# Phi of linear attention moved from VectorE to ScalarE and GpSimd in a macaron block

## The chip, the cores and the metric

The kernel runs on one core of one Trainium2 chip. The metric is device microseconds of one execution. TensorE (PE in the rows; PEld is its weight load), VectorE (DVE), ScalarE (ACT), GpSimd (POOL) and SyncE (SP, which issues most DMAs) each run their own instruction stream and meet only at semaphores.

## The reference

`x` is 2048 tokens of 128 numbers, float32.

```python
x = x + 0.5 * ffn(layernorm(x))            # 8 experts, top 2, gelu, 128 -> 512 -> 128
x = x + attn(layernorm(x))
x = x + 0.5 * ffn(layernorm(x))            # the same weights again

# attn, 16 heads of 8
phi = lambda y: elu(y) + 1.0               # = max(y, 0) + exp(min(y, 0))
q, k, v = phi(split(x @ Wq.T + bq)), phi(split(x @ Wk.T + bk)), split(x @ Wv.T + bv)
numer = einsum('bhnd,bhnde->bhne', q, cumsum(einsum('bhnd,bhne->bhnde', k, v), axis=2))
denom = einsum('bhnd,bhnd->bhn', q, cumsum(k, axis=2))
return merge(numer / (denom + 1e-6)) @ Wo.T + bo
```

## The kernel before

The 2048 tokens are 16 tiles of 128 tokens. There are three stages: a first expert stage (gate, routing, 39 slots of 128 rows gathered by GpSimd, two layers, rows scattered back, and a combine), the attention, and a second expert stage of the same shape. Each stage needs the whole of the one before it for its routing or its running sums. The change lies in the attention stage alone, about 156 to 249 us of the profiled execution.

Attention goes tile by tile, in the loop `attn`, written out at both ends and otherwise a hardware loop over pairs of tiles; every engine has its own copy of the loop, with its order written by hand. Buffers of a tile are double, by `r = i % 2`; the PSUM bank of the projection, `qkv_bank`, is single. For tile i:

- ScalarE normalizes it (`xa`, L565), copies its transpose (`xaT`, L572); TensorE projects it into `qkv_bank` (`project`, L1106 and L1108).
- `pre` on ScalarE: `neg` = relu(-y) of q and k (L575), `v` into `vx` (L578), later `expo` = exp(-neg) (L583). Between them from the third pair on stands the copy `xnT` of a finished tile (L559).
- `phi` on VectorE (L805): one instruction, `qk` = max(qkv_bank, 0) + expo, 128x256. It also gives `qkv_bank` back to TensorE, which waits for it in `project`.
- `outer` on GpSimd (L438): the outer products `kv` of k and v, 128x1024.
- TensorE turns q (L1126), then sums `kv` and k over the tile's tokens (L1131, L1133, L1135, into `prefix_bank`), turns the previous tile's `merged` (L1113), multiplies q with the running state (L1146), projects the previous tile's output (`out_proj`, L1117 and L1118), projects tile i + 2, and adds tile i to the state (L1151).
- VectorE: `prod` = prefix times q (L868), `local` its sums (L872), `nd` (L876), the residual of the previous tile into `x` (L897), the state, its statistics (L901), `merged` (L891).
- ScalarE's `post` copies the turned `merged` (`mT`, L588), on which L1117 waits.

Beside this, finished tiles are normalized for the second expert stage. `ln3_moments` on GpSimd, after every even tile's `outer` from tile 4 on, makes scale and shift of two tiles by nine small instructions (L447 to L460); ScalarE's `norm_3` (`xn_ring`, L554) waits for the last of them. In ScalarE's order of a tile, `norm_3` stands after the copy `qT` and ahead of `post` and of `pre` of tile i + 2.

At the start, `phi` of tile 0 stands on VectorE inside `combine` of the first expert stage, ahead of the sums into `x` (L818) of the last two tiles, whose statistics then go through `variance` (ends with L660) and through GpSimd's root (L416), which stands on GpSimd between `outer` of tile 0 and `outer` of tile 1.

Of the kernel before, what the change touches and what calls it, by code (L numbers as in the profile page):

```python
# [22 lines left out]
ALU = mybir.AluOpType  # L23
ACT = mybir.ActivationFunctionType
AX = mybir.AxisListType

P = 128
# [3 lines left out]
def at_least(eng, sem, value):  # L31

    if isinstance(value, int) and value <= 0:
        return
    eng.wait_ge(sem, value)


def macaron_kernel(nc, x_d, Wq, bq, Wk, bk, Wv, bv, Wo, bo, Wg, W1b, W2, b2, out_d):
# [4 lines left out]
    NT = T // P  # L43
# [17 lines left out]
    with ExitStack() as ctx:  # L61
        def sb(name, shape, dt=F32):
            return ctx.enter_context(nc.sbuf_tensor(name, shape, dt))
# [117 lines left out]
        expo = sb("expo", [P, 2, 2 * P])  # L181
        qk = sb("qk", [P, 2, 2 * P])
# [42 lines left out]
        y_ps, y_sb = map(sem, ("y_ps", "y_sb"))  # L225
        y_loaded = [[sem(f"y_loaded{k}_{c}") for c in range(NC)] for k in range(TOPK)]
        xa_sb, xa_ps, xaT_sb, qkv_ps = map(sem, ("xa_sb", "xa_ps", "xaT_sb", "qkv_ps"))
        neg_sb, exp_sb, v_sb, phi_sb = map(sem, ("neg_sb", "exp_sb", "v_sb", "phi_sb"))
        qT_ps, qT_sb, kv_sb, prefix_ps = map(sem, ("qT_ps", "qT_sb", "kv_sb", "prefix_ps"))
        state_ps, state_sb = map(sem, ("state_ps", "state_sb"))  # L230
        prod_sb, local_sb, nd_sb, den_sb, rden_sb = map(sem, ("prod_sb", "local_sb", "nd_sb", "den_sb", "rden_sb"))
# [28 lines left out]
        qkv_bank = banks[:, 4, 0:QD]  # L260
# [74 lines left out]
        def _(pool):  # L335
            g = nc.gpsimd
# [92 lines left out]
            add_first(0)  # L429

            def outer(i, r):
                pool.wait_ge(phi_sb, i + 1)
                pool.wait_ge(v_sb, i + 1)
                at_least(pool, prefix_ps, i - 1)
                k4 = qk[:, r, P:2 * P].rearrange("p (h d) -> p h d", h=H).unsqueeze(1).to_broadcast([P, DH, H, DH])
                v4 = vx[:, r, 0:DH, :].unsqueeze(3).to_broadcast([P, DH, H, DH])
                o4 = kv[:, r, :, :].rearrange("p e (h d) -> p e h d", h=H)
                g.tensor_tensor(o4, k4, v4, ALU.mult).then_inc(kv_sb, 1)  # L438
# [23 lines left out]
            outer(0, 0)  # L462
            reciprocal_root(1, CH, NT)
            outer(1, 1)
            outer(2, 0)
            outer(3, 1)
# [12 lines left out]
        def _(act):  # L479
            s = nc.scalar  # L480
# [87 lines left out]
            def pre(i, r, gate=None):  # L568

                act.wait_ge(xa_ps, i + 1)  # L570
                at_least(act, qkv_ps, i - 1)
                s.copy(xaT[:, r, :], xa_bank).then_inc(xaT_sb, 1)  # L572
                act.wait_ge(qkv_ps, i + 1)
                at_least(act, exp_sb, i - 1)
                s.activation(neg[:, r, :], qkv_bank[:, 0:2 * P], ACT.Relu, scale=-1.0).then_inc(neg_sb, 1)  # L575
                at_least(act, kv_sb, i - 1)
                at_least(act, state_ps, i - 1)
                s.copy(vx[:, r, 0:DH, :], qkv_bank[:, 2 * P:QD].rearrange("p (h d) -> p d h", h=H)).then_inc(v_sb, 1)  # L578
                if gate is not None:
                    turned_3(gate, r, xn_bank)  # L580
                act.wait_ge(neg_sb, i + 1)
                at_least(act, phi_sb, i - 1)
                s.activation(expo[:, r, :], neg[:, r, :], ACT.Exp, scale=-1.0).then_inc(exp_sb, 1)  # L583
# [53 lines left out]
        def _(dve):  # L637
            v = nc.vector
# [157 lines left out]
                output(NS // RING - 1, RING - 2)  # L796
                output(NS // RING - 1, RING - 1)

            def phi(i, r):

                dve.wait_ge(exp_sb, i + 1)
                at_least(dve, local_sb, i - 1)
                at_least(dve, kv_sb, i - 1)
                at_least(dve, state_ps, i - 1)
                v.scalar_tensor_tensor(out=qk[:, r, :], in0=qkv_bank[:, 0:2 * P], scalar=0.0, in1=expo[:, r, :],  # L805
                                       op0=ALU.max, op1=ALU.add).then_inc(phi_sb, 1)

            def combine(f):

                for c in range(NC):  # L810
                    dve.wait_ge(b2_ps, NC * f + c + 1)
                    xc = x[:, c * CH:(c + 1) * CH, :].rearrange("p t d -> p (t d)")
                    v.tensor_tensor(xc, banks[:, 2 + c, :], xc, ALU.add).then_inc(b2_added, 1)
                for t in range(NT):
                    dve.wait_ge(x_first, (NT * f + t) // 2 + 1)
                    if t % CH == 0:
                        dve.wait_ge(y_loaded[1][t // CH], 16 * (f + 1))
                    v.scalar_tensor_tensor(out=x[:, t, :], in0=y_back[:, 1, t, :],  # L818
                                           scalar=half_w[:, 1, t:t + 1], in1=y_back[:, 0, t, :],
                                           op0=ALU.mult, op1=ALU.add).then_inc(x_final if f else x_mid, 1)  # L820
                    if f == 0 and t:
                        dve.wait_ge(x_mid, t)
                        v.bn_stats(stats[:, t - 1, :], x[:, t - 1, :]).then_inc(stats_ready, 1)
                        if t == CH:

                            dve.wait_ge(stats_ready, CH)
                            variance(0, CH, att_var)
                    if f == 0 and t == NT - 3:
                        phi(0, 0)
                    if f == 0 and t == 2 * CH - 2:  # L830
                        attention_shift(0, 0, CH)
                if f == 0:
                    dve.wait_ge(x_mid, NT)
                    v.bn_stats(stats[:, NT - 1, :], x[:, NT - 1, :]).then_inc(stats_ready, 1)
                    dve.wait_ge(stats_ready, NT)
                    variance(CH, NT, att_var)
# [64 lines left out]
                v.bn_stats(stats[:, bass.ds(i, 1), :].rearrange("p a d -> p (a d)"),  # L901
                           x[:, bass.ds(i, 1), :].rearrange("p a d -> p (a d)")).then_inc(stats_ready, 1)

            def attn(i, r, phis=True):
                if phis:
                    phi(i + 1, 1 - r)
                attend(i, r)
                if isinstance(i, int) and i == 0:
                    attention_shift(1, CH, NT)
# [4 lines left out]
                for r in range(2):  # L914
                    attn(2 * j + r, r)
            attn(NT - 2, 0)
            attn(NT - 1, 1, phis=False)
            residual(NT - 1)
            moments(NT - 1)

# [7 lines left out]
        def _(pe):  # L928
# [169 lines left out]

            def project(i, r, gate=None):

                at_least(pe, phi_sb, i)
                at_least(pe, exp_sb, i)
                if gate is not None:
                    pe.wait_ge(xnT_sb, 2 * gate + r + NC)
                    turn_3(gate, r, xn_bank)
                mm(qkv_bank, ones2[:, :], bias_2[:, 0:QD], start=True, stop=False)  # L1106
                pe.wait_ge(xaT_sb, i + 1)
                mm(qkv_bank, xaT[:, r, :], wqkv, start=False, stop=True).then_inc(qkv_ps, 1)  # L1108
# [11 lines left out]
            def attn(j, r, lead=True):  # L1120
                i = 2 * j + r
# [29 lines left out]
                mm(state_bank, qk[:, r, P:2 * P], vx[:, r, :, :].rearrange("p e h -> p (e h)"),  # L1151
                   start=first, stop=True, skip_group_check=True).then_inc(state_ps, 1)
                if not lead:
                    pe.wait_ge(phi_sb, NT)
                    pe.wait_ge(exp_sb, NT)
                    pe.wait_ge(xnT_sb, 2 * gate + r + NC)
                    turn_3(gate, r, xn_bank)

# [57 lines left out]
```

## Time and profile before

| | |
|---|---|
| median of 3 runs | 391.83 us (389.28 to 392.2) |
| span of the profiled execution | 386.4 us |
| the profiled execution's own time | not listed beside its span |
| mean granted TensorE clock | 0.922 of full speed |
| busy, share of the span | PE 81%, POOL 63%, DVE 59%, ACT 34% |
| `phi`, 16 instructions on VectorE | 425 ns each |
| `outer`, 16 instructions on GpSimd | 1966 ns each |
| DMA, mean over the span | 106 GB/s |

The span is from the first to the last instruction; the run's time holds 5.4 us more than it at the median. Shares are over all three stages, so they do not say what holds the attention stage: its own stretch has to be read.

### The profile page before, as it was taken

How to read it: one execution, taken by the hardware profiler on the slowest of the kernel's cores; microseconds unless marked ns; L12 is line 12 of the kernel's file. 1: busy time of each engine (PE TensorE's matmuls, PEld its weight loads, DVE VectorE, ACT ScalarE, POOL GpSimd, SP SyncE). 2: the span in 40 equal slices, each digit the busy share in tenths (PEclk: the TensorE clock that was granted, in tenths of full speed). 3: DMA queues.
4: the chain of work that ended last, by engine and by line, in shares of the span. 5: the costliest groups of instructions: out<-in, count | busy, mean ns of one | idle time of the engine just before them, and what ended most of it. 6: DMA issues, size and time to landing. Idle time of an engine off the chain costs nothing. (4 is left out here: it accounts for less than half of the span.)

```text
span 386.4 us, 8420 instructions
## 1 busy us (share of the span) xinstructions
PE 311.2 (81%) x1969; PEld 244.5 (63%) x1970; DVE 229.5 (59%) x590; ACT 133.3 (34%) x375; POOL 243.4 (63%) x316
## 2 busy tenths in 40 slices
PE   2865689989898894899999999567898898989840
PEld 2833479878787761466677776423897788778810
DVE  6889455443334355979888889697443333334336
ACT  2105434323332235324445553341342233323222
POOL 4037677777777754555665666437677777777644
PEclk9996999999999996599999999656999999999985
DMA  7540565655445508000000000002675455455247
GB/s 194 155 122 0 143 192 155 163 153 163 142 144 155 135 9 220 0 0 1 15 14 14 14 14 15 28 0 79 152 188 172 133 149 149 141 162 151 73 135 198
DMA packets 35363, 40.97 MB, mean 106 GB/s; under 512 B 4999, under 2 KB 22034, under 8 KB 35344
## 3 DMA queue, kind: packets, MB, share of 16 engines
q1 hardware_dynamic: 30352, 31.44, 29.9%
q0 software_dynamic: 4992, 9.32, 8.5%
q8 instruction: 7, 0.11, 0.1%
q14 instruction: 12, 0.10, 0.1%
HBM read 33.39 MB, written 8.26 MB: 108 GB/s over the span
## 5 line engine op out<-in xcount | busy, mean ns | idle before, releaser
L406 POOL DMA_INDIRECT y_rows<-y_tile,dst_row x78 | 78.7, 1010 | 26.9 <-issue 21.8
L399 POOL DMA_INDIRECT xg<-xn_rows,src_row x78 | 76.0, 975 | 29.6 <-issue 22.3
L1020 PE MATMUL banks<-xgT,w1b 128*128 128x128 f32 x624 | 85.7, 280 | 2.3 <-DMA w1b<-in_W1b 1.4
L765 DVE TENSOR_TENSOR h_pre<-banks,w1b 128x512 f32<-128x512 f32 x78 | 53.9, 691 | 56.6 <-PE banks L1020 53.2
L1029 PE MATMUL banks<-w,h_act 128*128 x624 | 87.3, 283 | 0.2
L1020 PEld LDWEIGHTS banks<-xgT,w1b 128*128 128x128 f32 x624 | 75.6, 191 | 5.0 <-DMA w1b<-in_W1b 1.7
L1029 PEld LDWEIGHTS banks<-w,h_act 128*128 128x128 f32 x624 | 75.4, 191 | 4.2 <-issue 0.8
L515 ACT COPY xgT<-banks 128x128 f32<-128x128 f32 x78 | 20.8, 266 | 126.0 <-PE banks L1039 126.0
L775 DVE COPY y_tile<-banks 128x128 f32<-128x128 f32 x78 | 22.7, 291 | 63.0 <-DMA y_rows<-y_tile,dst_row 55.7
L522 ACT ACTIVATE h_act<-h_pre 128x512 f32<-128x512 f32 x78 | 49.3, 632 | 5.7 <-DVE h_pre L765 4.9
L438 POOL TENSOR_TENSOR kv<-qk,vx 128x1024 f32<-128x1024 f32 x16 | 31.5, 1968 | 27.6 <-DVE qk L805 27.6
L1039 PE MATMUL banks<-ident,xg 128*128 128x128 f32 x78 | 23.9, 307 | 22.6 <-DMA xg<-xn_rows,src_row 20.4
L1039 PEld LDWEIGHTS banks<-ident,xg 128*128 128x128 f32 x78 | 10.9, 140 | 32.6 <-issue 29.4
L935 PE MATMUL banks<-blank 128*128 128x512 bf16 x61 | 24.3, 570 | 6.5 <-DVE x L818 5.2
L868 DVE TENSOR_TENSOR prod<-banks,qk 128x1152 f32<-128x1152 f32 x16 | 21.7, 1357 | 7.0 <-PE banks L1135 7.0
L1131 PE MATMUL banks<-kv,tri 128*128 128x384 f32 x64 | 24.7, 511 | 0.0
L872 DVE TENSOR_REDUCE local<-prod 128x144 f32<-128x1152 f32 x16 | 21.7, 1353 | 0.6
L935 PEld LDWEIGHTS banks<-blank 128*128 128x128 bf16 x61 | 7.7, 133 | 20.9 <-issue 16.3
L818 DVE SCALAR_TENSOR_TENSOR x<-y_back,half_w 128x128 f32<-128x128 f32 x32 | 15.9, 533 | 8.4 <-DMA y_back<-y_rows 8.4
L387 POOL TENSOR_TENSOR hi_val<-hi_hot,pair_no 128x312 bf16<-128x312 bf16 x8 | 10.8, 1377 | 15.8 <-DVE hi_hot L719 15.8
L423 POOL TENSOR_TENSOR y_back<-y_back,x 128x256 f32<-128x256 f32 x16 | 11.5, 748 | 11.3 <-ACT y_back L541 11.3
L575 ACT ACTIVATE neg<-banks 128x256 f32<-128x256 f32 x16 | 6.1, 384 | 31.7 <-PE banks L1108 31.7
(181 smaller groups left out, 433.6 us busy)
## 6 DMA issues: line engine op xcount, KB each, us to landing
w1b<-in_W1b SPq DMA_DIRECT2D x78, 258.0 KB
y_back<-y_rows SPq DMA_DIRECT2D x16, 256.0 KB, 4.7
xg<-xn_rows,src_row POOLq DMA_INDIRECT x78
y_rows<-y_tile,dst_row POOLq DMA_INDIRECT x78
x<-in_L_attn_x SPq DMA_DIRECT2D x4, 256.0 KB, 3.4
xn_rows<-xn SPq DMA_DIRECT2D x4, 256.0 KB, 2.6
xn_rows<-xn_ring SPq DMA_DIRECT2D x16, 64.0 KB, 1.5
out<-x SPq DMA_DIRECT2D x4, 256.0 KB, 2.5
```

The source lines that it names most:

```text
L399: g.indirect_dma_start(out=xg[:, n % RING, :], out_offset=None, in_=xn_rows[f][:, :], in_offset=bass.IndirectOffsetOnAxis(ap=src_row[:, n: ...
L406: g.indirect_dma_start(out=y_rows[f][:, :], out_offset=bass.IndirectOffsetOnAxis(ap=dst_row[:, i:i + 1], axis=0), in_=y_tile[:, i % RING, ...
L438: g.tensor_tensor(o4, k4, v4, ALU.mult).then_inc(kv_sb, 1)
L522: s.activation(h_act[:, r, :], h_pre[:, r, :], ACT.Gelu_apprx_tanh).then_inc(h_gelu, 1)
L765: v.tensor_tensor(h_pre[:, r, :].rearrange("p (c n) -> p c n", c=FC), h_bank(r).rearrange("p (c n) -> p c n", c=FC), w1b[:, r, DF:DF + FC] ...
L775: v.tensor_copy(y_tile[:, r, :], y_bank(r)).then_inc(y_sb, 1)
L868: v.tensor_tensor(prod[:, :].rearrange("p (b e n) -> p b e n", b=3, n=P), prefix_bank.rearrange("p b (e n) -> p b e n", n=P), q4, ALU.mult ...
L935: mm(banks[:, bank, :], blank[:, 0:P], blank[:, :], start=True, stop=True)
L1020: last = mm(h_bank(q)[:, c * P:(c + 1) * P], w1b[:, q, c * P:(c + 1) * P], xgT[:, q, :], start=True, stop=True)
L1029: last = mm(y_bank(r), h_act[:, r, c * P:(c + 1) * P], w2[:, bass.ds(col + c * P, P)], start=(c == 0), stop=(c == FC - 1))
L1039: pe.transpose(xg_bank, xg[:, slot_r, :], ident[:, :]).then_inc(xg_ps, 1)
L1131: mm(prefix_bank[:, b, :], tri[:, :], kv[:, r, b * n:(b + 1) * n, :].rearrange("p e n -> p (e n)"), start=True, stop=True)
```

## The change

VectorE's `phi` goes away. ScalarE makes the positive part, relu of the projection, from PSUM into `qk`, between the copy of v and the exponential. GpSimd adds the exponential to it in place, ahead of `outer`. TensorE's `project` and its tail now wait for ScalarE's new instruction where they waited for `phi` and the exponential.

```diff
             def outer(i, r):
+                pool.wait_ge(relu_sb, i + 1)
+                pool.wait_ge(exp_sb, i + 1)
+                g.tensor_tensor(qk[:, r, :], qk[:, r, :], expo[:, r, :], ALU.add).then_inc(phi_sb, 1)
                 pool.wait_ge(phi_sb, i + 1)
                 pool.wait_ge(v_sb, i + 1)
...
                 s.copy(vx[:, r, 0:DH, :], qkv_bank[:, 2 * P:QD].rearrange("p (h d) -> p d h", h=H)).then_inc(v_sb, 1)
+                at_least(act, prod_sb, i - 1)
+                s.activation(qk[:, r, :], qkv_bank[:, 0:2 * P], ACT.Relu).then_inc(relu_sb, 1)
                 if gate is not None:
                     turned_3(gate, r, xn_bank)
                 act.wait_ge(neg_sb, i + 1)
...
-            def phi(i, r):
-
-                dve.wait_ge(exp_sb, i + 1)
-                at_least(dve, local_sb, i - 1)
-                at_least(dve, kv_sb, i - 1)
-                at_least(dve, state_ps, i - 1)
-                v.scalar_tensor_tensor(out=qk[:, r, :], in0=qkv_bank[:, 0:2 * P], scalar=0.0, in1=expo[:, r, :],
-                                       op0=ALU.max, op1=ALU.add).then_inc(phi_sb, 1)
...
-                    if f == 0 and t == NT - 3:
-                        phi(0, 0)
...
-            def attn(i, r, phis=True):
-                if phis:
-                    phi(i + 1, 1 - r)
+            def attn(i, r):
                 attend(i, r)
...
             def project(i, r, gate=None):
 
-                at_least(pe, phi_sb, i)
-                at_least(pe, exp_sb, i)
+                at_least(pe, relu_sb, i)
...
                 if not lead:
-                    pe.wait_ge(phi_sb, NT)
-                    pe.wait_ge(exp_sb, NT)
+                    pe.wait_ge(relu_sb, NT)
                     pe.wait_ge(xnT_sb, 2 * gate + r + NC)
```

## Rows read from the trace of the kernel before

**Rows 1.** Windows, 185 to 235 us: busy time of each engine (and instructions), granted clock.
```profile
185.00:235.00 50.00, 49.51 (x240) 35.29 (x238) 44.48 (x100) 24.61 (x90) 30.63 (x56) 1.00 0.05 14
```

**Rows 2.** Waits, 158 to 245 us: total us, times, longest us.
```profile
DVE prod L868 <- PE banks L1135: 7.0, 13, 2.3
...
ACT xn_ring L554 <- POOL shift L460: 2.3, 4, 1.1
```

**Rows 3.** GpSimd's instructions by line and shape: count, busy us, mean ns of one.
```profile
L438 POOL TENSOR_TENSOR kv<-qk,vx 128x1024 f32<-128x1024 f32 x16 | 31.5, 1968 | 27.6 <-DVE qk L805 27.6
L423 POOL TENSOR_TENSOR y_back<-y_back,x 128x256 f32<-128x256 f32 x16 | 11.5, 748 | 11.3 <-ACT y_back L541 11.3
```

**Rows 4.** Timeline, two tiles in the middle: start us, duration us, engine, line.
```profile
207.78 0.38 ACT L575 ACTIVATE neg<-banks 128x256 f32<-128x256 f32 x1 [2.06 <-PE banks L1108]
...
208.08 0.27 ACT L578 COPY vx<-banks 128x128 f32<-128x128 f32 x1
...
208.40 0.43 ACT L583 ACTIVATE expo<-neg 128x256 f32<-128x256 f32 x1
...
209.14 0.42 DVE L805 SCALAR_TENSOR_TENSOR qk<-banks,expo 128x256 f32<-128x256 f32 x1
...
209.73 1.97 POOL L438 TENSOR_TENSOR kv<-qk,vx 128x1024 f32<-128x1024 f32 x1 [2.80 <-DVE qk L805]
...
214.17 0.20 POOL L460 TENSOR_TENSOR shift<-halves,rstd 128x2 f32 x1 [0.17 <-POOL rstd L458]
...
214.72 0.49 ACT L554 ACTIVATE xn_ring<-x,shift,rstd 128x128 f32 x1 [0.37 <-POOL shift L460]
...
215.24 0.27 ACT L588 COPY mT<-banks 128x128 f32<-128x128 f32 x1
...
215.67 0.18 PEld L1117 LDWEIGHTS banks<-bias,ones 2*128 2x128 f32 x1
...
217.81 0.95 PEld L1131 LDWEIGHTS banks<-kv,tri 128*128 128x128 f32 x4
...
218.39 0.43 ACT L583 ACTIVATE expo<-neg 128x256 f32<-128x256 f32 x1
```

**Rows 5.** Timeline, the start of the attention stage.
```profile
159.02 0.43 ACT L583 ACTIVATE expo<-neg 128x256 f32<-128x256 f32 x1
...
159.83 0.34 DVE L818 SCALAR_TENSOR_TENSOR x<-y_back,half_w 128x128 f32<-128x128 f32 x1
159.99 2.00 POOL L438 TENSOR_TENSOR kv<-qk,vx 128x1024 f32<-128x1024 f32 x1 [2.62 <-DVE qk L805]
...
160.29 1.85 DVE L818 SCALAR_TENSOR_TENSOR x<-y_back,half_w 128x128 f32<-128x128 f32 x1
...
162.47 0.55 PEld L1131 LDWEIGHTS banks<-kv,tri 128*128 128x128 f32 x2 [0.41 <-POOL kv L438]
...
163.44 0.17 DVE L660 TENSOR_SCALAR var<-v_dif 128x12 f32<-128x12 f32 x1
...
165.96 1.97 POOL L438 TENSOR_TENSOR kv<-qk,vx 128x1024 f32<-128x1024 f32 x1
...
167.98 0.94 PEld L1131 LDWEIGHTS banks<-kv,tri 128*128 128x128 f32 x4
...
170.47 0.14 PEld L1113 LDWEIGHTS banks<-ident,merged 128*128 128x128 f32 x1 [0.47 <-DVE merged L891]
```

**Rows 6.** Timeline, the last tile of the attention stage.
```profile
234.14 0.19 POOL L460 TENSOR_TENSOR shift<-halves,rstd 128x2 f32 x1 [0.17 <-POOL rstd L458]
...
234.67 1.97 POOL L438 TENSOR_TENSOR kv<-qk,vx 128x1024 f32<-128x1024 f32 x1 [0.34 <-DVE qk L805]
...
236.69 0.94 PEld L1131 LDWEIGHTS banks<-kv,tri 128*128 128x128 f32 x4 [0.23 <-POOL kv L438]
```

**Rows 7.** Timeline, an early tile, without normalization of finished rows.
```profile
173.61 0.42 ACT L583 ACTIVATE expo<-neg 128x256 f32<-128x256 f32 x1
...
174.44 0.37 DVE L891 TENSOR_TENSOR merged<-nd,rden 128x128 f32<-128x128 f32 x1
```

More of the change, by code:

```diff
@@ L227, in macaron_kernel @@
         xa_sb, xa_ps, xaT_sb, qkv_ps = map(sem, ("xa_sb", "xa_ps", "xaT_sb", "qkv_ps"))
-        neg_sb, exp_sb, v_sb, phi_sb = map(sem, ("neg_sb", "exp_sb", "v_sb", "phi_sb"))
+        neg_sb, exp_sb, v_sb, phi_sb, relu_sb = map(sem, ("neg_sb", "exp_sb", "v_sb", "phi_sb", "relu_sb"))
         qT_ps, qT_sb, kv_sb, prefix_ps = map(sem, ("qT_ps", "qT_sb", "kv_sb", "prefix_ps"))
@@ L916, in _ @@
             attn(NT - 2, 0)
-            attn(NT - 1, 1, phis=False)
+            attn(NT - 1, 1)
             residual(NT - 1)
```

## The prediction

> **What bounds the kernel now.** I read the attention stage by itself, since nothing else is edited: first the windows, to see which engine has no room; then the waits, to see who stands still for whom; then the timeline of two tiles, to follow one tile's data from engine to engine. In the windows TensorE is busy for 49.51 of 50.00 us at the full granted clock (1.00, its 2.4 GHz level), VectorE for 44.48, GpSimd for 30.63, ScalarE for 24.61 [rows 1]. So TensorE's stream sets the pace, and VectorE is close behind: the waits show that it stood 7.0 us in all, at 13 tiles, until TensorE's prefix sums were there [rows 2]. The exponentials of two even tiles in succession start at 208.40 and 218.39, so a pair of tiles takes 9.99 us [rows 4].
>
> Another wait tells how near the remaining engines are: ScalarE waited 2.3 us for GpSimd's shift, 1.1 of it at once [rows 2]. In the middle this is part of a chain from an even tile's phi to TensorE. `kv` starts at 209.73; GpSimd's nine small instructions follow it and the shift ends at 214.17 + 0.20 = 214.37, 4.64 us after the start of `kv`. ScalarE can start `xn_ring` only at 214.72 (0.35 later), `mT` at 215.24 (0.52 later), and L1117 starts at 215.67 without a listed wait [rows 4]. `mT` lasts 0.27 us, and a handoff to TensorE takes about 0.05 (`kv` of the last tile ends at 236.64, L1131 starts at 236.69 [rows 6]), so L1117 could have started at 215.56. The room in this chain is 0.11 us for a pair. It is the place to look at; GpSimd's 61% in the windows hides it.
>
> **The change, part by part.** *Out of VectorE:* 16 instructions of 0.42 us [rows 4], 6.7 us. `phi` stands ahead of `prod`, and `prod` waits for TensorE [rows 2]. Without `phi` it waits 0.42 us longer and starts at the same moment. What is late next is what was late before, TensorE's prefix, so I value this at nothing. If that cover were gone it would be worth up to 0.42 us for each of 15 tiles; that is a rival below. The release of `qkv_bank` by ScalarE instead of `phi` comes sooner but TensorE reaches `project` well after both, so it is nothing too.
>
> *Into ScalarE:* one 128x256 relu from PSUM, the same as `neg`, 0.38 us. Instructions on this engine overlap at their ends: `vx` starts 0.30 after `neg` starts [rows 4], so the added one pushes what follows by 0.30. Behind it in ScalarE's queue stand `xnT`, the exponential, `xa`, `qT`, `norm_3` and `post`. It also adds a wait for `prod` two tiles back; TensorE hands `prod` its prefix well ahead of projecting this tile, so nothing queues behind that wait. ScalarE is idle for half of the window [rows 1] and `qT` has room. What counts is that the exponential, hence phi, is 0.30 later.
>
> *Into GpSimd:* an add, 128x256, of two SBUF tiles, ahead of `outer`. The trace has the same shape and operands at L423, 0.75 us [rows 3]. Those ran beside a busy VectorE; the bound below comes from a line through L423 and L438: (1968 - 748) / 768 = 1.59 ns a column, and I let the fixed part be 0.1 us smaller, 0.65. The bound above is a blocked one, 1.1 us (0.75 and the 0.37 of a `merged` [rows 7] in front). I take 0.75, the row of the same shape. Two handoffs go with it, into it and from it to `kv`, where there was one: the exponential ended at 208.83, `phi` at 209.56, and `kv` started 0.17 later [rows 4]; the handoff to TensorE above was 0.05. I take 0.12 for each.
>
> *The middle.* `kv` now starts at 208.83 + 0.30 + 0.12 + 0.75 + 0.12 = 210.12, where it started at 209.73: 0.39 later. It ends at 212.09, and its L1131 stands half a pair, 5.0 us, ahead of the one at 217.81, at 212.8, so `kv` itself is covered by 0.7 us. But the chain behind it is not: L1117 gets its input 0.39 later less the room of 0.11, 0.28 us late. As TensorE has no idle time to take it up and the next even exponential comes after this L1117 in TensorE's stream, each pair grows by 0.28. An odd tile's `kv` stands behind the small instructions: from the shift's end 0.05 + 0.75 + 0.12 + 1.97 = 2.89 us to its end; TensorE wants it at 217.81, which is 3.44 after 214.37 (and late by the same 0.39 less 0.28), so 0.4 us are left. Pairs with this chain in the hardware loop: tiles 6, 8, 10 and 12, four of them, 4 x 0.28 = 1.1 us. At tile 4 the chain was already late (the 1.1 us wait [rows 2]), but there `phi` stood far back on VectorE too, so I count nothing. Bounds: 0.65 for the add and 0.05 for handoffs give 0.04, 0.2 in all; 1.1 gives 0.63, 2.5 in all.
>
> *The end.* The last tile's `kv` started at 234.67 and TensorE already stood waiting for it (0.23 us) [rows 6]. On GpSimd it follows the shift, which ended at 234.33 and now ends 0.39 later, 234.72; then 0.05, the add 0.75, 0.12: `kv` at 235.64, 0.97 later. No tile follows to cover it. The second routing needs this tile. I count 0.95 (0.7 to 1.4).
>
> *The start.* Tile 0's exponential ends at 159.45, now 159.75; with 0.12, 0.75, 0.12 `kv` starts at 160.74, not 159.99. L1131 waited for it (0.41 us) [rows 5], so 0.75 us goes straight through. The second way in is tile 1: `kv` of tile 1 started at 165.96, 2.35 after `var` was ready at 163.61. In this stretch VectorE's L818 took 1.85 us while `kv` ran, against 0.34 for the one before it, and ended 0.15 after it [rows 5]: two instructions that read two SBUF tiles each got in each other's way. With `kv` until 162.74 the statistics start some 0.2 later than now; then the add comes ahead of `kv`: 165.96 + 0.2 + 0.87 = 167.03, 1.07 later, and L1131 of tile 1 at 167.98 was just served. But TensorE stood 0.47 us at L1113 for `merged` right after [rows 5], which takes up that much: 0.6 by this way, less than 0.75. I take 0.75 (0.5 to 1.1).
>
> *A meeting on the port.* In early tiles the exponential ends at 173.61 + 0.42 = 174.03, so the add runs from about 174.45 to 175.2, and `merged`, which reads two SBUF tiles, wants to run at 174.44 [rows 7]. If the add is first, `merged` ends up to 0.4 us late; TensorE turns it 0.3 to 0.4 us after its end, so most reaches TensorE, and then the next exponential is late and misses `merged`. So it hits about one tile in two of tiles 1 to 3: one hit, 0.45 us (0 to 0.9). The Trainium skill, page "SBUF — State Buffer", section "Who interferes with whom", states it as a rule: a VectorE instruction with two SBUF inputs contends with a GpSimd instruction that reads SBUF, and the issue order decides who blocks. The 1.85 us of L818 agree. By that rule the change turns `phi`, which had one input in PSUM, into an instruction that can block `merged` at every tile; by the rows it does so only where the two meet.
>
> **The sum.** 0.75 at the start + 0.45 + 1.1 in the middle + 0.95 at the end = 3.25 us later. The second expert stage is not edited and starts so much later; what lies around the span does not change. The profiled span would go from 386.4 to 389.7, and the median, 5.4 us above the span, from 391.83 to 395.1.
>
> **The rivals.** (a) *The engine relieved was the bound.* If VectorE's stream, not TensorE's, carries the pace (44.48 us of 50 and its handoffs), 15 tiles give 0.42 each, 6.3 us, less the start and end of 1.7: 4.6 us faster, 387.2. For it: VectorE has only some 11% of room. Against it: 7.0 us of waiting for TensorE, and 49.51 us busy. It would decide if `prod` started ahead of its present distance to L1135. (b) *The longer GpSimd path is hidden.* If the add runs near 0.65 us with short handoffs and no meeting, the sum is 0.5 + 0 + 0.2 + 0.7 = 1.4: 393.2. For it: VectorE's work beside L423 may have lengthened that row. (c) *GpSimd becomes the pace.* If the add is blocked or slow (1.1 us) it costs 2.5 in the middle, 1.1 at the start, 1.4 at the end and 0.9 at the meetings: 5.9 us, 397.7. It decides from about 0.25 us per pair more than I take: then also odd `kv` eats its 0.4 us of room. (d) *The change does not act:* phi is made elsewhere but the wait that ends last everywhere is TensorE's own; 391.8. That is (b) taken to its end.
>
> **Chances.** Forecast (2 to 4.5 us slower) 0.55; (c) 0.20; (b) with (d) 0.17; (a) 0.08. About 1% (3.9 us) is what a measurement of this kernel can tell from no change, its three runs being 2.9 us apart. Of the forecast about a third lies above 3.9. Slower by over 1%: 0.20 + 0.18 = 0.38. Faster by over 1%: 0.06. The rest, 0.56, is within 1%. The range leaves out (a), part of (b) and the far end of (c): 391.8 to 398.0.
>
> **What would show it.** In the changed trace: `prod` waits for L1135 by some 0.4 us more per tile; the new add lasts about 0.75 us; `kv` of an even tile starts 1.3 us after the exponential's end where it was 0.9 after; ScalarE's wait for the shift and L1117's wait for `mT` grow by about 0.3 us per pair, and the pair from 9.99 to 10.27; TensorE's waits for `kv` grow at the first and last tile to 1.1 to 1.2 us each. I am wrong if the pair keeps 9.99 us or shortens, if the add is far from 0.75 us, or if the time moves in the expert stages.

## The result, and the profile after

The changed kernel takes 394.61 us at the median of 9 runs (393.33 to 397.12); the kernel before, on the same chip, 391.81 us (9 runs). The ratio is 1.0093 with a 95% interval of 1.0067 to 1.012, so by it the change costs about 3.6 us (the two medians alone are 2.8 us apart). A second series of it, run with the last experiments, gave 1.0059 (1.0022 to 1.0096), or 2.3 us. The forecast was 395.1 us and a cost of 3.25 us. Every ratio in this document is to the kernel before as timed in the same series, on the same chip. One profiled execution, that of `no_add` below, was a slow one of its kernel (394.77 us, where the times run from 388.76 to 395.1), so of its trace the middle, which ran at the full clock, is what is compared.

The spans of the two profiled executions are 6.5 us apart (386.4 and 392.9). To see which part belongs to the change, I take five moments from the timeline: ScalarE's first normalization of the stage, `prod` of tiles 1, 6 and 14, and VectorE's copy of the gate's logits, with which the routing of the second expert stage begins. In the kernel before:

```profile
155.34 0.88 ACT L565 ACTIVATE xa<-x,shift,rstd 128x128 f32<-128x128 f32 x2 [2.10 <-DVE shift L664]
...
170.65 1.35 DVE L868 TENSOR_TENSOR prod<-banks,qk 128x1152 f32<-128x1152 f32 x1
...
195.15 1.36 DVE L868 TENSOR_TENSOR prod<-banks,qk 128x1152 f32<-128x1152 f32 x1 [0.22 <-PE banks L1135]
...
235.02 1.36 DVE L868 TENSOR_TENSOR prod<-banks,qk 128x1152 f32<-128x1152 f32 x1 [0.43 <-PE banks L1135]
...
245.55 0.24 DVE L674 COPY logit<-banks 128x96 f32<-128x96 f32 x1
```

In the changed kernel the same instructions have other line numbers:

```profile
156.91 0.88 ACT L568 ACTIVATE xa<-x,shift,rstd 128x128 f32<-128x128 f32 x2 [1.58 <-DVE shift L669]
...
172.82 1.36 DVE L862 TENSOR_TENSOR prod<-banks,qk 128x1152 f32<-128x1152 f32 x1 [1.36 <-PE banks L1126]
...
197.68 1.36 DVE L862 TENSOR_TENSOR prod<-banks,qk 128x1152 f32<-128x1152 f32 x1 [0.96 <-PE banks L1126]
...
238.66 1.36 DVE L862 TENSOR_TENSOR prod<-banks,qk 128x1152 f32<-128x1152 f32 x1 [0.92 <-PE banks L1126]
...
250.14 0.24 DVE L679 COPY logit<-banks 128x96 f32<-128x96 f32 x1
```

The stage begins 1.57 us later, though nothing ahead of it was edited, and what follows the logits takes 142.76 us (392.9 - 250.14) where it took 140.85. These 3.5 us are not the edit's: over the thirteen profiles of this record the stage begins between 153.87 and 157.83 us, and what follows the logits takes 140.75 to 143.54 us. The stage itself, from the first to the last of these rows, grew from 90.21 to 93.23 us, by 3.02; in the second series' profile it takes 92.41 us, 2.20 more. Cut at the same moments:

| stretch, us | before | changed | changed, second series | forecast of the growth | growth, both series |
|---|---|---|---|---|---|
| first normalization to `prod` 1 | 15.31 | 15.91 | 15.41 | 0.75 | 0.60, 0.10 |
| `prod` 1 to `prod` 6 | 24.50 | 24.86 | 24.69 | 0.45 | 0.36, 0.19 |
| `prod` 6 to `prod` 14, "the middle" | 39.87 | 40.98 | 40.87 | 1.1 | 1.11, 1.00 |
| `prod` 14 to the logits, "the end" | 10.53 | 11.48 | 11.44 | 0.95 | 0.95, 0.91 |

The windows of the middle, in the columns of [rows 1]:

```profile
190.00:240.00 50.00, 50.00 (x239) 35.33 (x238) 39.66 (x89) 26.40 (x98) 36.34 (x65) 1.00 0.05 13
```

TensorE is full, VectorE fell from 44.48 to 39.66 us and GpSimd rose from 30.63 to 36.34. The waits, in the columns of [rows 2]:

```profile
DVE prod L862 <- PE banks L1126: 13.6, 15, 1.4
...
PEld banks L1122 <- POOL kv L441: 4.2, 3, 1.9
```

`prod`'s wait for TensorE grew from 7.0 to 13.6 us: nearly all of the 6.7 us taken off VectorE became waiting. TensorE's waits for `kv` are now 4.2 us in all, where [rows 5, 6] had 0.41 and 0.23. Where [rows 4] followed an even tile, these follow one in the changed kernel:

```profile
211.72 0.44 ACT L588 ACTIVATE expo<-neg 128x256 f32<-128x256 f32 x1
...
212.31 0.73 POOL L434 TENSOR_TENSOR qk<-qk,expo 128x256 f32<-128x256 f32 x1 [1.96 <-ACT expo L588]
...
213.20 1.97 POOL L441 TENSOR_TENSOR kv<-qk,vx 128x1024 f32<-128x1024 f32 x1 [0.16 <-PE banks L1126]
...
217.52 0.27 ACT L608 COPY qT<-banks 128x128 f32<-128x128 f32 x1
...
217.67 0.20 POOL L463 TENSOR_TENSOR shift<-halves,rstd 128x2 f32 x1 [0.17 <-POOL rstd L461]
...
218.04 0.14 PEld L1089 LDWEIGHTS banks<-ident,xa 128*128 128x128 f32 x1
...
218.22 0.49 ACT L557 ACTIVATE xn_ring<-x,shift,rstd 128x128 f32 x1 [0.42 <-POOL shift L463]
...
218.29 0.30 PEld L1080 LDWEIGHTS banks<-wg,xnT 128*128 128x128 f32 x2
...
218.62 0.24 ACT L593 COPY mT<-banks 128x128 f32<-128x128 f32 x1
...
218.95 0.18 PEld L1108 LDWEIGHTS banks<-bias,ones 2*128 2x128 f32 x1
```

The exponential ends at 212.16, the add (0.73 us) starts 0.15 later and `kv` at 213.20, 1.04 after the exponential where it was 0.90; the shift ends at 217.87 and L1108 starts at 218.95. From the exponential's end to there it is 6.79 us; the forecast had added up 6.82. The chain itself was ready a little sooner: `mT` ends at 218.86, and at the tiles where TensorE is listed as waiting for `mT` it starts 0.05 after its end, so 218.91, or 6.75 us. The chain was 0.04 us short of being the limit here. The gate's product L1080 starts 0.25 us after the load of L1089 ahead of it, and the forecast has nothing for that. In TensorE's order the wait for `qT` stands just ahead of this product. In the kernel before the same neighbours are 0.11 apart:

```profile
219.09 0.26 ACT L603 COPY qT<-banks 128x128 f32<-128x128 f32 x1
...
219.87 0.14 PEld L1097 LDWEIGHTS banks<-ident,xa 128*128 128x128 f32 x1
...
219.98 0.30 PEld L1088 LDWEIGHTS banks<-wg,xnT 128*128 128x128 f32 x2
```

There the copy `qT` ends at 219.35, 0.63 us ahead of the gate's product. In the changed kernel it ends at 217.79, 0.50 ahead, and TensorE has come to wait for it. The list of waits has none at this place; only the distances show it, and the experiments below test it.

The start and the end, as in [rows 5] and [rows 6]:

```profile
163.82 0.94 PEld L1122 LDWEIGHTS banks<-kv,tri 128*128 128x128 f32 x4 [1.28 <-POOL kv L441]
...
168.55 1.97 POOL L441 TENSOR_TENSOR kv<-qk,vx 128x1024 f32<-128x1024 f32 x1
...
169.19 1.35 DVE L875 TENSOR_SCALAR den<-nd 128x16 f32<-128x16 f32 x1
...
170.57 0.94 PEld L1122 LDWEIGHTS banks<-kv,tri 128*128 128x128 f32 x4 [1.90 <-POOL kv L441]
```

```profile
238.09 0.20 POOL L463 TENSOR_TENSOR shift<-halves,rstd 128x2 f32 x1 [0.17 <-POOL rstd L461]
...
239.06 1.97 POOL L441 TENSOR_TENSOR kv<-qk,vx 128x1024 f32<-128x1024 f32 x1
...
241.07 0.94 PEld L1122 LDWEIGHTS banks<-kv,tri 128*128 128x128 f32 x4 [0.97 <-POOL kv L441]
...
247.55 0.47 PE L1104 MATMUL banks<-ident,merged 128*128 128x128 f32 x1 [0.42 <-DVE merged L885]
```

At the end the add follows the shift and `kv` starts 0.97 us after the shift's start, where it was 0.53; TensorE's wait grew from 0.23 to 0.97 us. Of the 0.95 us that this stretch grew, 0.65 lie in the step from `prod` of tile 14 to that of tile 15, which takes 4.66 us where it took 4.01. The other 0.30 come after the last `prod`, where TensorE's granted clock fell earlier: it is 0.52 from 247 to 248 in the changed kernel, while in the kernel before it is 1.00 up to 244. The turn of the last `merged` takes 0.47 us in the changed kernel (the last row above) and took 0.33 before:

```profile
243.24 0.33 PE L1113 MATMUL banks<-ident,merged 128*128 128x128 f32 x1 [0.43 <-DVE merged L891]
```

At the start TensorE's wait for tile 0 grew from 0.41 to 1.28 us, and a wait of 1.90 us for tile 1 is new. `kv` of tile 1 begins at 168.55, 11.64 us after the stage's first normalization, where it was 165.96 - 155.34 = 10.62. And `den`, a 128x16 instruction, took 1.35 us on VectorE: it ended with `kv`.

### The profile page after: what moved, and what is told of

It reads as the page before. It is cut to its first block and busy times, and to the rows that moved or that the text cites. A ratio compares the mean times of both kernels' runs of the same rounds, so it can differ in the third digit from the quotient of the medians.

```text
span 392.9 us, 8400 instructions
## 1 busy us (share of the span) xinstructions
PE 310.5 (79%) x1964; PEld 246.1 (63%) x1970; DVE 225.9 (57%) x574; ACT 137.4 (35%) x391; POOL 255.0 (65%) x332
## 5 line engine op out<-in xcount | busy, mean ns | idle before, releaser
L1012 PE MATMUL banks<-xgT,w1b 128*128 128x128 f32 x624 | 88.5, 286 | 1.9 <-DMA w1b<-in_W1b 1.1
L1012 PEld LDWEIGHTS banks<-xgT,w1b 128*128 128x128 f32 x624 | 78.5, 198 | 4.4 <-DMA w1b<-in_W1b 1.3
L862 DVE TENSOR_TENSOR prod<-banks,qk 128x1152 f32<-128x1152 f32 x16 | 21.7, 1358 | 13.6 <-PE banks L1126 13.6
L927 PE MATMUL banks<-blank 128*128 128x512 bf16 x56 | 21.8, 549 | 8.0 <-DVE x L814 5.5
L1122 PE MATMUL banks<-kv,tri 128*128 128x384 f32 x64 | 23.6, 491 | 3.3 <-POOL kv L441 3.3
L434 POOL TENSOR_TENSOR qk<-qk,expo 128x256 f32<-128x256 f32 x16 | 11.7, 729 | 17.3 <-ACT expo L588 17.3
L387 POOL TENSOR_TENSOR hi_val<-hi_hot,pair_no 128x312 bf16<-128x312 bf16 x8 | 10.8, 1378 | 16.3 <-DVE hi_hot L724 16.3
```

Of the source, the lines that this page charges most:

```text
L862: v.tensor_tensor(prod[:, :].rearrange("p (b e n) -> p b e n", b=3, n=P), prefix_bank.rearrange("p b (e n) -> p b e n", n=P), q4, ALU.mult ...
L927: mm(banks[:, bank, :], blank[:, 0:P], blank[:, :], start=True, stop=True)
L1012: last = mm(h_bank(q)[:, c * P:(c + 1) * P], w1b[:, q, c * P:(c + 1) * P], xgT[:, q, :], start=True, stop=True)
L1122: mm(prefix_bank[:, b, :], tri[:, :], kv[:, r, b * n:(b + 1) * n, :].rearrange("p e n -> p (e n)"), start=True, stop=True)
```

## The experiments

The first group asks which of the change's parts makes the loss. The first leaves the exponential out of phi.

**no_add**

```diff
             def outer(i, r):
                 pool.wait_ge(relu_sb, i + 1)
                 pool.wait_ge(exp_sb, i + 1)
-                g.tensor_tensor(qk[:, r, :], qk[:, r, :], expo[:, r, :], ALU.add).then_inc(phi_sb, 1)
-                pool.wait_ge(phi_sb, i + 1)
...
-                pe.wait_ge(phi_sb, i + 1)
+                pe.wait_ge(exp_sb, i + 1)
```

> The changed kernel with GpSimd's add left out, so phi is only the positive part (the exponential is computed and read by nobody). VectorE is relieved, ScalarE has its extra relu, GpSimd has its old load. The attention stage is measured from the first normalization of a tile on ScalarE to VectorE's copy of the gate's logits (before 90.2 us, after 93.2), its middle from prod of tile 6 to prod of tile 14, four pairs (before 39.9, after 41.0). Theory (GpSimd's longer queue is the whole loss, VectorE's relief is worth nothing): stage 89.6 to 90.3, middle 39.8. Rival (ScalarE's added 0.3 us makes the loss): middle stays 41.0, stage about 93. Rival (VectorE was the bound, its relief is masked by the add): middle 36.5 to 38, stage 84 to 87.

Measured: ratio 1.0008 (0.997 to 1.0047), median 390.94 us. The middle stayed at 40.91 us, the rival's number and not the theory's 39.8. The stage took 96.22 us in this trace, more than either theory expected; 3.2 us of its growth lie between `prod` of tile 1 and of tile 6. Two places of the timeline matter, of which the first shows where these begin:

```profile
170.06 1.72 DVE L872 TENSOR_SCALAR den<-nd 128x16 f32<-128x16 f32 x1
...
172.63 0.33 PE L1101 MATMUL banks<-ident,merged 128*128 128x128 f32 x1 [1.86 <-DVE merged L882]
...
225.00 0.27 ACT L605 COPY qT<-banks 128x128 f32<-128x128 f32 x1
...
225.51 0.14 PEld L1086 LDWEIGHTS banks<-ident,xa 128*128 128x128 f32 x1
...
225.78 0.30 PEld L1077 LDWEIGHTS banks<-wg,xnT 128*128 128x128 f32 x2
```

`kv` of tile 2 now starts so early that it runs beside `den` of tile 0, which takes 1.72 us; `merged` is late, and TensorE waits 1.86 us for it. In the stretches from 170 to 175 and from 175 to 180 the granted clock is 0.85 and 0.50, and `prod` of tile 2 comes 8.3 us after that of tile 1 instead of 4.8. In the middle, the distance from the end of `qT` (225.27) to the gate's product (225.78) is 0.51 us and the product is 0.27 behind the load ahead of it: the same delay as in the changed kernel, without any add. So the middle is not lost on GpSimd alone: it stays lost without the add.

**add_on_vector**

```diff
+            def phi(i, r):
+                dve.wait_ge(relu_sb, i + 1)
+                dve.wait_ge(exp_sb, i + 1)
+                v.tensor_tensor(qk[:, r, :], qk[:, r, :], expo[:, r, :], ALU.add).then_inc(phi_sb, 1)
...
-            def attn(i, r):
+            def attn(i, r, phis=True):
+                if phis:
+                    phi(i + 1, 1 - r)
```

> The changed kernel with the add given back to VectorE at phi's old place; ScalarE keeps the relu and the release of the bank. Theory: the middle is as before, 39.8 to 40.0, and the stage 90.2 to 90.8 (only tile 0's exponential, 0.3 us late, counts). Rival (ScalarE's added instruction, which delays the exponential, qT and mT): middle 41.0, stage about 93.

Measured: ratio 1.0004 (0.998 to 1.0028), median 390.85 us; middle 40.91 us, end 10.73 us. The stage took 93.56 us in the profile, the rival's number and no less than in the changed kernel, because the first stretch took 17.32 us: TensorE's granted clock is 0.50 from 160 to 170 us there. The middle again went against the theory:

```profile
216.69 0.27 ACT L605 COPY qT<-banks 128x128 f32<-128x128 f32 x1
...
217.20 0.14 PEld L1096 LDWEIGHTS banks<-ident,xa 128*128 128x128 f32 x1
...
217.45 0.30 PEld L1087 LDWEIGHTS banks<-wg,xnT 128*128 128x128 f32 x2
```

`qT` ends at 216.96 and the product starts 0.49 later. What this kernel shares with the changed one is ScalarE's added relu, with its wait for `prod` and its earlier release of the bank; with them the middle costs 1.0 us wherever the add is. (qT_post_first below keeps the wait and the release and gets nearly all of it back, so it is the relu's place in ScalarE's order that costs.) What it does not share is the loss at the end (10.73 against 11.48; the step to the last `prod` is back at 4.01 us), and the timed runs are faster: on this chip post_first, whose stage takes 92.76 us like the change's, is at 1.0102 (1.006 to 1.0145), and the two intervals do not meet. By the timed runs most of the 2 to 3.6 us hangs on GpSimd's add after all, but outside the middle.

**add_twice**

```diff
                 pool.wait_ge(exp_sb, i + 1)
+                at_least(pool, spare_sb, i)
+                g.tensor_tensor(spare[:, :], qk[:, r, :], expo[:, r, :], ALU.add).then_inc(spare_sb, 1)
                 g.tensor_tensor(qk[:, r, :], qk[:, r, :], expo[:, r, :], ALU.add).then_inc(phi_sb, 1)
```

> The changed kernel with a second add of the same size, to a spare tile, ahead of the add on GpSimd. Theory: each pair takes 0.8 us more by the chain of the even tile (add, kv, small instructions, xn_ring, mT), and up to 0.2 more since an odd tile's kv has only 0.4 us of room: middle 44.1 to 44.9; 0.75 us each at the start and the end: stage 97.5 to 99. Rival (the loss is ScalarE's): middle 41.0 to 41.5, stage about 94. Rival (GpSimd's queue has room in the middle and only start and end are lost): middle 41.0, stage 94.7.

Measured: ratio 1.0211 (1.0175 to 1.0247) from 4 runs, median 398.37 us; stage 98.29 us, as expected; middle 43.43 us, 0.7 under the theory's lowest; end 12.35 us (0.87 more than the change).

```profile
220.98 0.19 POOL L466 TENSOR_TENSOR shift<-halves,rstd 128x2 f32 x1 [0.17 <-POOL rstd L464]
...
222.22 0.18 PEld L1111 LDWEIGHTS banks<-bias,ones 2*128 2x128 f32 x1 [0.59 <-ACT mT L596]
...
224.26 0.41 DVE L878 TENSOR_SCALAR den<-nd 128x16 f32<-128x16 f32 x1
```

The shift ends at 221.17, and L1111, the output projection, waits 0.59 us for `mT`: here the even tile's chain is the limit. A pair takes 10.86 us (`prod` at 221.06 and 231.92) and took 10.21 in the changed kernel, 0.65 more for a second add of 0.74 us. So in the changed kernel this chain lay about 0.1 us behind the limit that held (0.04 by the rows above), and was no limit itself. (`den`, 0.41 us, ran beside `kv` here at every other tile.)

**post_first**

```diff
-                if gate is not None:
-                    norm_3(gate, r)
                 if not (known and i == 0):
                     post(i - 1, 1 - r)
+                if gate is not None:
+                    norm_3(gate, r)
```

> The changed kernel with ScalarE's copy mT put ahead of norm_3, so that TensorE's output projection no longer waits, through ScalarE's order, for GpSimd's shift. The GpSimd work is untouched. Theory (the middle is lost in that chain): middle back to 39.9 to 40.2, stage 92.0 to 92.4, as start and end stay lost. Rival (kv itself, or meetings on the port, slow the middle): middle stays 41.0, stage 93.2. Rival (the later xn_ring makes TensorE wait at its transposition instead): middle 40.6 to 41.5.

Measured: ratio 1.0102 (1.006 to 1.0145), median 394.21 us; middle 40.98 us, as in the change. Taking the chain away alone gives nothing, which fits what add_twice showed. The theory of one limit had fallen. The new one had two, close together: ScalarE's `qT`, which the relu pushes 0.3 us later at every tile, and just behind it the even tile's chain on GpSimd. The second group separates them two by two.

**qT_first**

```diff
                 s.copy(qT[:, r, :], qT_bank).then_inc(qT_sb, 1)
+                if not (known and (i == 0 or i + 2 >= NT)):
+                    norm(i + 2, r)
...
-                if not (known and i + 3 >= NT):
-                    norm(i + 3, 1 - r)
```

> The changed kernel with ScalarE's normalization of the next tile (xa) moved behind the copy qT, so qT comes about 0.4 us earlier; all else as it is. In the middle of the changed kernel TensorE's gate product starts 0.48 us after the end of qT at every tile, in the kernel before 0.63 to 0.67. New theory (the added relu pushes qT over TensorE's edge, 0.14 us at every tile; the GpSimd chain of the even tile lies just behind it): middle, four pairs from prod of tile 6 to prod of tile 14, 40.2 to 40.7 where the change has 41.0 and before has 39.9. Old theory (the GpSimd chain alone): 41.0. Rival (qT alone): 39.9.

Measured: middle 40.47 us, inside the 40.2 to 40.7 of the new theory; ratio 1.0049 (1.0021 to 1.0078), median 391.24 us.

```profile
217.55 0.28 ACT L608 COPY qT<-banks 128x128 f32<-128x128 f32 x1
...
218.46 0.14 PEld L1089 LDWEIGHTS banks<-ident,xa 128*128 128x128 f32 x1
...
218.65 0.30 PEld L1080 LDWEIGHTS banks<-wg,xnT 128*128 128x128 f32 x2
...
219.11 0.24 ACT L593 COPY mT<-banks 128x128 f32<-128x128 f32 x1
...
219.41 0.18 PEld L1108 LDWEIGHTS banks<-bias,ones 2*128 2x128 f32 x1 [0.24 <-ACT mT L593]
```

`qT` now ends at 217.83, 0.82 us ahead of the gate's product. But at this tile L1108 waits for `mT`, which is 0.24 us late behind `xn_ring`: the second limit has come forward. Tiles take 5.0 and 5.15 us in turn, where they took 5.1 each. The start became worse:

```profile
171.79 1.85 DVE L885 TENSOR_TENSOR merged<-nd,rden 128x128 f32<-128x128 f32 x1
...
173.70 0.14 PEld L1104 LDWEIGHTS banks<-ident,merged 128*128 128x128 f32 x1 [1.67 <-DVE merged L885]
```

`merged` of tile 0 took 1.85 us beside GpSimd's `kv` of tile 2, and TensorE waited for it.

**qT_post_first** is the two edits together.

> The move of qT_first together with that of post_first, in the changed kernel. New theory (two limits, one just behind the other): middle 39.8 to 40.0, as before; start and end stay lost, so the ratio to before is 1.004 to 1.007. If qT alone made the loss, this equals qT_first. If some third thing (kv, port) holds the middle: above 40.3.

Measured: middle 40.18 us, ratio 1.0051 (1.0022 to 1.0079), median 392.28 us.

```profile
217.29 0.28 ACT L608 COPY qT<-banks 128x128 f32<-128x128 f32 x1
...
218.34 0.30 PEld L1080 LDWEIGHTS banks<-wg,xnT 128*128 128x128 f32 x2
...
219.01 0.18 PEld L1108 LDWEIGHTS banks<-bias,ones 2*128 2x128 f32 x1
```

Here `qT` ends 0.77 us ahead of the gate's product, and L1108 starts without a listed wait. From `prod` of tile 7 to that of tile 14 it takes 35.00 us; before it was 34.89, in the change 35.77, in post_first 35.77, in qT_first 35.29. Each edit alone gives nothing or half, both give nearly all: two limits one behind the other. The 0.2 us over the expected 39.8 to 40.0 lies at the step from tile 6 to tile 7, which takes 5.18 us in this kernel and in qT_first; I did not look for its cause.

**ends_on_vector**

```diff
-            outer(0, 0)
+            outer(0, 0, adds=False)
...
+            outer(NT - 2, 0)
+            ln3_moments(NT // 2 - 3)
+            outer(NT - 1, 1, adds=False)
...
+            phi(NT - 1, 1)
             attn(NT - 2, 0)
```

> The changed kernel with the add of the first and of the last tile given to VectorE, all others on GpSimd. Theory of the prediction (the first kv 0.75 us late, the last 0.7 to 0.95 late): from prod of tile 14 to the logits 10.6 to 10.8 us where the change has 11.5 and before 10.5; the middle stays at 41.0; the time falls by 0.7 to 1.5 us, so the ratio to before is 1.005 to 1.007. Rival (the end is lost elsewhere): 11.4, ratio 1.009.

Measured: end 10.22 us, 1.26 less than in the change and 0.3 less than before; middle 41.05 us.

```profile
241.47 0.62 PEld L1136 LDWEIGHTS banks<-kv,tri 128*128 128x128 f32 x3 [0.20 <-POOL kv L442]
```

VectorE's add stands early (238.94), `kv` follows at 239.45, and TensorE's wait for it is 0.20 us. The step from `prod` of tile 14 to that of tile 15 is back at 4.01 us, as before, so this part of the end is lost where the forecast said. The rest of the 1.26 us goes with TensorE's granted clock, which in this profile is still 1.00 from 248 to 249, when the last `merged` is projected; in the changed kernel it was 0.50 there. Yet the ratio stayed at 1.0096 (1.0058 to 1.0134), median 392.97 us, so the expected fall in time did not show. In its timeline `kv` of tile 1 still begins 11.77 us after the first normalization: helping tile 0 alone did nothing, as tile 1's add and the late statistics still stand ahead of that `kv`.

**before_qT_post_first**

> Both moves in the kernel before, as a candidate. TensorE is busy throughout there, so the middle stays at 39.8; only the 0.5 us that TensorE stood at the first pair with moments and some of its waits for mT in the first tiles can go: stage 89.3 to 90.2, ratio 0.997 to 1.001. If qT mattered there too, the middle would fall below 39.7.

The two moves on ScalarE in the kernel before gave 1.0005 (0.9981 to 1.0029), median 389.8 us, middle 39.92 us, stage 89.89 us. Nothing was waiting for `qT` there, and TensorE's stream is full.

**head_on_vector** (edit as in ends_on_vector, for tiles 0, 1 and 2)

```diff
             for i in range(2):
+                phi(i + 1, 1 - i)
                 attn(i, i)
```

> The changed kernel with the adds of tiles 0, 1 and 2 on VectorE at phi's old places, the others on GpSimd. So far kv of tile 1 starts 11.6 us after the first normalization in the change (before 10.6), and kv of tiles 1 and 2 follow so closely that den or merged of tile 0, on VectorE, take 0.5 to 1.85 us beside them. Theory (the start is lost to the late kv of tiles 0 and 1 and to those meetings): kv of tile 1 starts 10.6 to 10.8 us after it, den stays 0.17 and merged below 0.4 us for tile 0, the middle stays 41.0, ratio 1.003 to 1.006. Rival (start not lost by the change, only TensorE's clock varies there): ratio stays 1.008 to 1.010.

Measured: ratio 1.0074 (1.0046 to 1.0101), median 392.85 us; middle 40.98 us. `kv` of tile 1 begins 10.85 us after the first normalization, near the expected 10.6 to 10.8, and `prod` of tile 1 at 15.11. But `den` of tile 0 still took 0.69 us, beside `kv` of tile 1 (it had been expected at 0.17), and `merged` of tile 1 took 0.88 beside the add of tile 3. The ratio lies above the range I gave and below the rival's, so this one does not decide how much of the time is lost at the start.

**head_end_qT_post** is head_on_vector with ends_on_vector's last tile and both moves on ScalarE.

> Adds of tiles 0, 1, 2 and 15 on VectorE, the other twelve on GpSimd, and ScalarE's two moves (qT ahead of xa, mT ahead of norm_3). Theory (start, middle and end are each named by now): middle 40.0 to 40.2, from prod of tile 14 to the logits at most 10.5, ratio 0.999 to 1.002, no better than before since TensorE's stream is full. Rival (something unnamed remains): ratio above 1.004. Rival (the relief of VectorE gives time once nothing else is late): ratio below 0.997.

Measured: ratio 1.0022 (0.9992 to 1.0052), median 390.32 us; middle 40.18 us, end 10.67 us, stage 90.79 us against 90.21 before. In this execution `kv` of tile 2 begins only after `den` and `merged` of tile 0, as in the kernel before:

```profile
168.06 0.17 DVE L888 TENSOR_SCALAR den<-nd 128x16 f32<-128x16 f32 x1
...
168.64 0.39 DVE L898 TENSOR_TENSOR merged<-nd,rden 128x128 f32<-128x128 f32 x1
...
169.42 1.97 POOL L442 TENSOR_TENSOR kv<-qk,vx 128x1024 f32<-128x1024 f32 x1 [2.46 <-DVE qk L813]
```

The middle has its expected value, the end is 0.2 us over it, and the ratio is a little over its range, but its interval holds no change at all. Neither rival's ratio was reached, but the interval reaches past 1.004, so up to 2 us unnamed is not ruled out. With all four places mended and twelve of the adds off VectorE the kernel is still not faster than before.

**after_again**

> The changed kernel once more, beside the two above on the same chip: ratio 1.007 to 1.012, middle 41.0, prod of tile 14 to the logits 11.5; the start of the stage may differ by 1 to 2 us, by when TensorE's clock rises.

Measured: ratio 1.0059 (1.0022 to 1.0096), median 392.37 us, under the range given; middle 40.87 us, end 11.44 us. Its stretches stand in the table above.

No version beat the kernel before.

## Why the prediction came out

The time (395.1 against 394.61) and the sum of the stage (3.25 against 3.02 and 2.20) held, in part by luck, as the terms show. The forecast of the span (389.7) did not hold: it became 392.9. The 5.4 us that the median was put above the span are no overhead. In every execution whose time and span are both listed they are 1.7 to 2.2 us apart; the profiled execution of the kernel before was simply a quick one. Taking the median plus the growth was right all the same.

Of the signs that the prediction named, three came as said: `prod` waits 0.44 us more per tile, the add takes 0.73 us, and a pair takes 10.21 us for 10.27. The waits for `kv` at the first and the last tile are 1.28 and 0.97 for 1.1 to 1.2. "`kv` starts 1.3 us after the exponential's end" was a slip: the prediction's own terms give 0.12 + 0.75 + 0.12 = 0.99, and 1.04 was measured. Two signs did not come: ScalarE's wait for the shift stayed at 0.38 to 0.42 us (0.37 before), and no wait of L1108 for `mT` is listed in the middle. Point by point:

*The bound.* "TensorE's stream sets the pace" held. VectorE's relief was worth nothing in the middle: no_add takes phi off VectorE and adds nothing on GpSimd, and its tiles take 5.1 us; qT_post_first, with VectorE relieved and the other delays of the middle gone, takes 40.18 us there and not less than the 39.87 of before. Rival (a) is refuted by these and by head_end_qT_post.

*The middle: the failed step.* The size came out (1.11 and 1.00 for 1.1), the place did not. The step that failed is the half sentence "ScalarE is idle for half of the window [rows 1] and `qT` has room". The room was about 0.15 us (0.63 from the end of `qT` to the gate's product, against the 0.48 to 0.51 that the kernels with the relu and the old order show there; what fills this time in TensorE's queue I did not measure), and the relu shifts it by 0.3. That costs about 0.13 us at each tile, 0.26 for a pair, beside which the 0.28 for a pair that I had put on GpSimd's chain fell out of sight: the two do not add, since while TensorE is held up by `qT` the chain gains the same time. The chain's own sum was right to 0.07 us (6.75 for 6.82), and qT_first shows it as the next limit. The prediction also counted one pair too many for it: at tile 12 ScalarE's order is already written out, `xn_ring` starts 0.03 us after the shift (228.07 to 228.10) instead of 0.35, and the chain has that much more room. By its own terms the forecast would have been 3 x 0.28 = 0.8 us. Two near-equal limits made a right number for a wrong reason, and only taking each away by itself, and both together, showed it.

*The end.* Right in size (0.95 and 0.91), but only two thirds of it in the place that was named. The step to the last `prod` grew by 0.65 us for the forecast 0.95, and ends_on_vector, no_add and add_on_vector all bring it back to 4.01. The other 0.30 lie behind the last `prod` and do not follow the add: that piece takes 6.82 us in the changed kernel and 6.82 in no_add, which has no add at all, and 6.25 in qT_first, which has it. It goes with the moment at which TensorE's clock falls: at 247 us in the changed kernel, at 244 in the kernel before (6.52 us), not before 249 in qT_first and ends_on_vector (6.21). Only before_qT_post_first does not fit (6.92 us, clock 1.00 to 243 and 0.91 to 244), so a second cause is open. The agreement to 0.01 us is luck.

*The start.* Smaller in the traces than forecast: 0.60 and 0.10 us for 0.75. The late `kv` of tile 1 was as forecast (1.02 later in one profile, 0.52 in the other, for 1.07), but TensorE's clock covers it. In the kernel before the granted clock is 0.52 from 156 to 166 us (its lower level, 1.2 GHz, for nearly all of it); in the changed kernel's profile it is 1.00 from 162 on, and the first four products of L1122 take 1.56 us instead of 2.77. The first series therefore hides over 1 us of loss here. Whether the change brings the earlier rise is open: qT_first, which has the same start, was at the lower level there and took 16.89 us to `prod` of tile 1, 1.58 more than before (part of it the late `merged`); and `prod` of tile 0 comes 9.0 to 9.4 us after the first normalization in five profiles and 10.3 to 11.3 in the other eight.

*The meeting.* One `merged` of 0.88 us at 176.62, as forecast; the step behind it takes 5.00 us for 4.72, so it cost 0.28 of the 0.45 forecast. (Another 0.16 of this stretch, in the first series only, is the step from tile 5 to 6, where `qT` is already late.) The forecast looked only at `merged`; the longest meeting was with `den`, 1.35 us, which reads one SBUF tile. It cost TensorE nothing in the changed kernel; in no_add, TensorE waited 1.86 us for the `merged` behind it. Two things let such meetings happen. The `kv` that `den` met in the changed kernel and in head_on_vector was that of tile 1: VectorE's order never kept these two apart, only time did (in the kernel before that `kv` ended 1.5 us ahead of `den`). The `kv` that `den` met in no_add, and `merged` in qT_first, was that of tile 2. In the kernel before, `phi` of tile 2 stood behind `merged` of tile 0 in VectorE's order, so that `kv` could not begin beside either. That order was a protection which the change removed and the prediction does not mention.

*The whole.* The traces put the loss of the middle on the relu, and the timed runs put nearly all of the loss on the add: add_on_vector is at 1.0004 though its middle takes 40.91 us. Its interval allows 1.1 us, so there is no contradiction, but how the cost of the whole divides is not settled. Of 3.6 or 2.3 us the middle has about 1.0 and the last `kv` about 0.65; the shares of the start and the meetings are known only as what is left.

## What to carry to other kernels

When an engine is full, moving work off its neighbour gains nothing, while each engine that takes the work on has consumers with a fixed distance to the full one: write down that distance for every consumer behind the added instruction, not only for the one that waits today. A right total does not confirm its terms; two limits within 0.1 us of each other show only when each is taken away alone and both together. An instruction's place in an order can also keep two engines apart in time, so ask of each removed one what it had been holding back. And a single profile of a stretch in which TensorE's clock changes level can be off by more than the effect: compare it over several profiles, or leave it out.

## What the runs showed of the hardware

VectorE's `den`, a tensor_scalar of 128x16 float32 from SBUF to SBUF, takes 0.16 us and took between 0.41 and 1.72 us (1.35 in the changed kernel, 1.72 in no_add, 0.41 in add_twice) when it began while GpSimd's 128x1024 product ran, ending with it; `nd`, `state` and `prod`, which read PSUM and one SBUF tile, never did. The Trainium skill, page "SBUF — State Buffer", section "Who interferes with whom", counts tensor_scalar among the instructions that can take the shared port pair when their operands meet certain conditions; the measured 1.35 us agree.

ScalarE's `xn_ring` starts 0.35 us after GpSimd's shift ends in the hardware loop (217.87 to 218.22) and 0.03 after it in the code written out behind the loop (228.07 to 228.10, 238.29 to 238.32).

TensorE fell from its full granted clock to 0.50 within 2 us after it had waited 1.86 us for `merged` in no_add; after waits of 1.67 us in qT_first, 1.90 in the changed kernel and 2.20 in head_on_vector it kept 1.00. So the length of the one wait does not tell these apart, and no run here shows what does.
